# Summing the squares of the gate's inner values: on VectorE ahead of one product, or in four accumulated products on TensorE

### What is the reference?

```python
def _ternary_linear(x, w):
    alpha = jnp.mean(jnp.abs(w))
    w_t = jnp.sign(w) * (jnp.abs(w) > 0.5 * alpha).astype(w.dtype)
    w_q = w + jax.lax.stop_gradient(w_t - w)
    rms = jnp.sqrt(jnp.sum(x * x, axis=-1, keepdims=True)) / jnp.sqrt(jnp.asarray(d, x.dtype))
    x_norm = x / (rms + EPS)
    return jnp.einsum('bsd,fd->bsf', x_norm, w_q)

h = jax.nn.gelu(_ternary_linear(x, w_up), approximate=False)   # 128 -> 512
return _ternary_linear(h, w_down)                              # 512 -> 128
...
x = x + attention(xn) * silu(gate(xn))
```

### What was edited?

Each square after a group's first is added on VectorE to the first chunk as soon as it is made. `sum` then makes one product per tile, of the first chunk alone, where it made four that accumulate.

```diff
-        "up2": {"pe": ["up2"], "act": ["up2"], "dve": ["sq1"]}, "up3": {"pe": ["up3"], "act": ["up3"], "dve": ["sq2"]},
-        "square": {"dve": ["sq3"]}, "sum": {"pe": ["sum"], "dve": ["sum"], "pool": ["rd0", "rd1"]},
+        "up2": {"pe": ["up2"], "act": ["up2"], "dve": ["sq1", "add1"]}, "up3": {"pe": ["up3"], "act": ["up3"], "dve": ["sq2", "add2"]},
+        "square": {"dve": ["sq3", "add3"]}, "sum": {"pe": ["sum"], "dve": ["sum"], "pool": ["rd0", "rd1"]},
...
             if piece == "sum":
                 pe.wait_ge(*act_m.at(f"up3{g}"))
-                pe.wait_ge(*dve_m.at(f"sq3{g}"))
-                for i in R4:
-                    for k in range(NF):
-                        ins = mm(GATE[:, 4 * i:4 * i + 4], gsq[:, k, i * P:(i + 1) * P], c["ones"][:, 0:4], start=(k == 0), stop=(k == NF - 1))
+                pe.wait_ge(*dve_m.at(f"add3{g}"))
+                for i in R4:
+                    ins = mm(GATE[:, 4 * i:4 * i + 4], gsq[:, 0, i * P:(i + 1) * P], c["ones"][:, 0:4], start=True, stop=True)
                 ins.then_inc(*pe_m.ends(f"sum{g}"))
...
                 v.tensor_tensor(gsq[:, k, :], gT[:, k, :], gT[:, k, :], ALU.mult).then_inc(*dve_m.ends(f"sq{k}{g}"))
+                if k:
+                    own(f"sq{k}{g}")
+                    v.tensor_tensor(gsq[:, 0, :], gsq[:, 0, :], gsq[:, k, :], ALU.add).then_inc(*dve_m.ends(f"add{k}{g}"))
```

### What does the profiler show before the change?

One profiled execution on the slowest core, in us unless ns is written; L12 is line 12 of the kernel. 1 busy time (PEld: TensorE's weight loads), 2 busy tenths in 40 slices (PEclk: granted clock), 3 DMA queues, 4 the chain that ended last, 5 costly groups with the idle time before them and its releaser, 6 DMA issues. The chain is left out here.

```text
span 1396.4 us, 23512 instructions
## 1 busy us (share of the span) xinstructions
PE 1217.7 (87%) x7228; PEld 580.1 (42%) x7228; DVE 930.2 (67%) x1352; ACT 778.4 (56%) x1466; POOL 140.1 (10%) x251
## 2 busy tenths in 40 slices
PE   4998999996877666999998999998999989999943
PEld 2887878884665555222222222221222212222232
DVE  3534545465344444788886888886888868888845
ACT  1343353534325542677776777766777767777710
POOL 3131312201001001000000000000000000000032
PEclk9999999997768887899998999998999999999975
DMA  4040111021400100331242043212313320441201
GB/s 112 1 89 1 31 24 32 17 25 23 46 3 1 23 1 2 33 33 15 22 33 35 3 32 34 22 18 31 26 18 26 33 31 6 33 34 18 18 4 30
DMA packets 114862, 35.61 MB, mean 25 GB/s; under 512 B 101311, under 2 KB 114543, under 8 KB 114734
## 3 DMA queue, kind: packets, MB, share of 16 engines
q1 hardware_dynamic: 114734, 33.99, 20.6%
HBM read 29.14 MB, written 4.83 MB: 24 GB/s over the span
## 5 line engine op out<-in xcount | busy, mean ns | idle before, releaser
L1666 DVE TENSOR_REDUCE mxp<-ps 128x1 f32<-128x1024 f32 x524 | 623.1, 1220 | 132.8 <-PE ps L1547 132.5
L1649 ACT ACTIVATE prob<-ps 128x512 f32<-128x512 f32 x1024 | 532.8, 605 | 180.9 <-PE ps L1557 180.8
L1557 PE MATMUL ps<-qb,kb 75*128 75x512 bf16 x1027 | 322.4, 391 | 17.9 <-ACT prob L1649 14.4
L1597 PE MATMUL ps<-prob,vh 128*32 128x512 f32 x2048 | 276.2, 612 | 0.0
L1545 PE MATMUL ps<-kb,qb 64*128 64x512 bf16 x524 | 206.6, 395 | 21.9 <-DVE mxp L1666 15.9
L1547 PE MATMUL ps<-ks,qs 64*128 64x512 bf16 x524 | 206.7, 395 | 0.0
L1545 PEld LDWEIGHTS ps<-kb,qb 64*128 64x128 bf16 x524 | 48.5, 93 | 336.6 <-issue 246.4
L1557 PEld LDWEIGHTS ps<-qb,kb 75*128 75x128 bf16 x1027 | 76.4, 97 | 174.0 <-ACT prob L1649 86.9
L1053 DVE TENSOR_REDUCE mxp<-ps 128x1 f32<-128x1024 f32 x32 | 39.2, 1224 | 84.5 <-PE ps L751 84.5
L1159 ACT COPY lv<-ps 128x512 f32<-128x512 f32 (+1 forms) x96 | 52.6, 550 | 76.1 <-PE ps L568 76.0
L1736 POOL CAST nms<-nmT 16x128 bf16<-16x128 f32 x17 | 4.8, 283 | 721.6 <-DVE nmT L1672 721.6
(11 more groups left out here) (270 smaller groups left out, 1191.0 us busy)
## 6 DMA issues: line engine op xcount, KB each, us to landing
qb<-qk_parts SPq DMA_DIRECT2D x162, 32.0 KB
kb<-qk_parts SPq DMA_DIRECT2D x162, 32.0 KB
qs<-qk_parts SPq DMA_DIRECT2D x144, 32.0 KB
ks<-qk_parts SPq DMA_DIRECT2D x144, 32.0 KB
qk_parts<-qkparts SPq DMA_DIRECT2D x16, 192.0 KB, 3.0
bias<-rel_table SPq DMA_DIRECT2D x16, 120.0 KB
w1e<-in_ffn_w SPq DMA_DIRECT2D x8, 176.0 KB, 2.6
w3e<-in_ffn_w SPq DMA_DIRECT2D x8, 176.0 KB, 2.7
```

Source lines behind the costliest of these rows:

```text
L1557: return mm(ps[:, EB + (j * NU + u) % ER, :], kb[j][0:KR, kt * P:(kt + 1) * P], qb[j][0:KR, q0:q0 + 512], start=True, stop=True)
L1597: ins = mm(ps[32 * n:32 * n + VW, OB, :], vh[:, j, kt, :], prob[:, v % RING, n, :], start=(v % HV == 0), stop=(v % HV == HV - 1))
L1649: nc.scalar.activation(prob[:, u // QUAD % RING, u % QUAD, :], ps[:, EB + (j * NU + u) % ER, :], ACT.Exp).then_inc(*act_s.ends(f"e{j}.{u}"))
L1666: return v.tensor_reduce(mxp[:, h % 2, f, pair:pair + 1], ps[:, bank:bank + 2, :].rearrange("p a t -> p (a t)"), AX.X, ALU.max)
```

### What were the times without the change?

| | |
|---|---|
| profiled execution | 1398.18 us, span 1396.4 us |
| PE busy | 1217.7 us (87%) |
| DVE busy | 930.2 us (67%) |
| ACT busy | 778.4 us (56%) |
| mean granted TensorE clock | 0.926 of full speed |

### What did the forecast say?

TensorE was taken to set the pace mostly between memory layers and attention, with short handovers. 11 us gone less 3.7 added is 7.3, about 6.7 after later handovers: predicted 1392.0 us, range 1386.0 to 1397.0.

### Did it help?

The changed kernel took 1381.58 us, the median of 4 runs (1378.76 to 1384.27), against 1397.76 us (1395.24 to 1399.06) for the kernel before on the same chip. The profiled execution took 1384.27 us, with a span of 1382.5 us.

The account below looks back on a forecast made before the run.

Parts of the forecast that it names:

- their price at the high clock: Gate sums on TensorE: the two that ran at the low clock give back only about 2.75 us each.
- four times 2.75, 11 us: Gate sums between memory layers and attention: going from 32 records to 8 per group gives back 11 us over four groups.
- the low clock lasts as long whatever is fed to TensorE: First two groups: clock returns only some 11 us after work starts, so work moving up into the gap runs slow.
- the two sums that ran at the low clock: Sums of the first two groups, 6.60 and 6.96 us at 0.57 of full speed; forecast to give back 2.75 us each.
- Five of the twelve: VectorE additions on the path: the last of groups 0, 1, 2, third of group 1, first of group 3; 3.7 us.
- The attention: The phase behind the gate stretch, some 850 us, should not change.
- The strongest way to a slower kernel: TensorE, idle more often, holds the low clock through neighbouring products; all twelve additions (8.8 us) delay row maxima; about 1402 us.

Follow-up runs that it names:

- the five other variants: Short sum without additions, 1378.19 us; additions without short sum, 1407.1; change in groups 0 and 1 alone, 1391.54; 2 and 3 alone, 1388.04; 128 columns with additions, 1384.67.

### Why was the prediction wrong?

**The main cause.** The kernel is faster because the sum records that went gave back the whole time that they had taken, and not only their price at the high clock. In the traces the four sums took 20.90 us of TensorE before the change and 4.85 after, 16.05 less. From the first sum to the attention all its other records together took only 0.8 us longer, and its idle time grew by 2.7 us, so that this stretch became 12.55 us shorter; the attention was 3.8 us shorter as well, and the first sum started 1.9 us later. And the long sums had themselves held the clock down, for their own records and for the work behind them. With as many sum products as before, each widened from 4 to 128 columns and read from its wider place, the kernel took 1384.24 us, 12.4 us less than the kernel before (ratio 0.9911). In its trace the same number of records, with the same 50.1 us of idle time, kept TensorE busy for 134.9 us in that stretch instead of 147.4, at a mean granted clock of 0.85 instead of 0.80. The change, which leaves 8 of 32 sum records per group, took 15.9 us less than the kernel before (0.9886).

**The step that failed: "four times 2.75, 11 us" for the sum products that go.** It priced them at the high clock, on the ground that the low clock lasts as long whatever is fed to TensorE, so that work that moves up runs slow instead. With the sums shortened and no additions made, the kernel took 1378.19 us, 18.6 us less than before: the term is 18.6, not 11. In its trace the sums took 16.05 us less than before and TensorE's other records behind the first sum 1.9 us less. The low clock did not last as long whatever was fed to TensorE: it hung on what TensorE was given. In the kernel before it fell from 0.94 to 0.63 behind the last group's sum while TensorE was busy 4.00 of 4.00 us, and the bias products that followed took 4.45 us where they take 3.07. Behind the short sum there, and behind a sum as long as before but 128 columns wide, it stayed at 1.00. In the first group, two kernels that came to a sum of 32 records with the same clock (0.92 over the stretch before) and the same wait of 1.62 us took 4.14 us for it and 6.36 for the down product with four columns, 3.81 and 3.84 with 128. The groups whose sums ran at the high clock were the ones most underrated: the change in groups 2 and 3 alone brought 9.6 us, where the forecast's terms give 4.0 (5.5 less twice 0.73), and in groups 0 and 1 alone 6.4 us, where they give 3.3.

The Trainium skill, in TensorE: Matmul & The Clock Gate, Part 1, has the clock set "based on how busy the PE has been recently", and in its section on HAM oscillation it lays a fall back to the low clock to gaps in which TensorE waits. The trace agrees that recent work moves the clock: it went from 0.94 to 0.63 behind the last group's long sum. It does not put that fall down to gaps alone: the last wait ahead of the sum, 1.32 us, was the same in the kernel with 128 columns, whose clock stayed at 1.00, and TensorE had no idle time between the sum's start and the fall. The measurement decides here: busy in the profile was not enough to keep the clock.

**What held of that step.** Work that moved up did run slower in groups 0 and 1: the down products took 6.11 and 6.74 us after the change against 5.52 and 5.67 before. That is 1.7 us given back, where 4.7 had been set aside for the two sums that ran at the low clock; over all of TensorE's other records it was the 0.8 us named above, as others ran faster, such as the bias products behind the last sum.

**The additions: right in the waits, not settled in the price.** Five of the twelve were forecast on the path at 0.73 us each, 3.7 us. TensorE's waits grew by 0.73, 1.45 (two additions), 0.72 and 0.73 us ahead of the sums of groups 0, 1 and 2 and of a row maximum in group 3, 3.6 us together. The kernel with the short sum took 1378.19 us without the additions and 1381.58 with them; the intervals of the two overlap, so that the 3.4 us between them agrees with the forecast but is not a sharp measure. Nor is the price the same everywhere: with four products of 128 columns per tile the additions made 0.4 us (1384.24 and 1384.67 us), and with the four-column products as before they made the kernel slower, ratio 1.0044 (1.0016 to 1.0071), in runs that lay in two places. They bring no gain of their own.

**The attention: not the cause, but not constant.** From its first transpose to the output phase it took 790.3 us in the trace before, where the forecast had some 850, and 786.5 us after. The kernel with 128-column sums had 791.2 us in its trace and was 12.4 us faster all the same, and the traces of the five other variants lay between 786.9 and 788.7 us. The differences lie in the turns of the attention's loop (193.26 and 194.04 us before, 191.69 and 191.50 after, for the second and third). Why a turn varies was not tried and stays open; so does how much of the 15.9 us is due to it, as one trace each cannot tell.

**The range: too narrow.** It reached from 12 us to 1 us below the kernel before, and the clock came into it as something that takes away. The strongest way to a slower kernel was the same thought, the low clock spreading as TensorE idles more. That shorter sums could raise the clock for themselves and the work behind them had no place in it: with the sums shortened and no additions the gain was 7.6 us above the price at the high clock.

### What carries over to other kernels?

Before pricing matmuls that are to go, look at the granted clock behind them as well as in them: a long train of products with very few columns can slow itself and the work that follows. Widening the sums here took 4.0 us off the sums and 8.5 us off TensorE's other records, in the traces. Where such a train cannot be dropped, try it with wider columns first; here that was a two-line change with no added work for VectorE, and it gave 12.4 us where the change gave 15.9. A forecast that takes the clock as fixed should be widened on both sides.

### What did the runs show of the hardware?

Products with weights of 128 columns took nearly the same time with 4 moving columns as with 128 (32 records in 3.63 and 3.74 us at the high clock), so that the narrow form saved next to nothing in itself. In the traces of this case nine trains of 32 records with four columns began at the high clock, and the clock fell in or behind each, with no gap inside the train (to 0.63 in the second 4 us from the start of the last group's); six such trains with 128 columns began at the high clock, and it stayed at 1.00 for 12 us from the start of each. Behind sums of eight records that began at the high clock it fell in five cases of nine, so that the long train is not the only thing that brings it down. And an unchanged program can lie in two places: the kernel with the additions and the long four-column sums took about 1396 us in three runs and 1406 to 1409 in seven, while the two kernels with 128-column sums spread over no more than 2.3 us in four runs each.
